# Another order for the stages in front of the attention heads, and second key stacks of 67 rows, copied by ScalarE or GpSimd

## Chip, cores and metric

The kernel is written for one Trainium2 chip and runs on 8 of its cores at once, without communication between them. The time is the device time in microseconds of the slowest core, as the median of several runs. All data are float32. Many operands of TensorE are stored as `float32r`, which rounds them; to keep the precision, such an operand is split into a rounded head and a rest, and the products of heads and rests are summed.

## The reference, cut to what matters

A layer in three parts on x of shape (2, 1024, 128): half a feed-forward block, attention with 16 heads of 64, half a feed-forward block again.

```python
x = x + 0.5 * ffn(layernorm(x))
x = x + attn(layernorm(x))
x = x + 0.5 * ffn(layernorm(x))

def ffn(x):                       # x_prev is x one token earlier, 0 ahead of the first
    xr = mu_r * x + (1 - mu_r) * x_prev
    xk = mu_k * x + (1 - mu_k) * x_prev
    return sigmoid(xr @ W_r.T) * (square(relu(xk @ W_k.T)) @ W_v.T)

def attn(x):                      # 16 heads of 64
    q, k, v = x @ wq.T + bq, x @ wk.T + bk, x @ wv.T + bv
    q, k = rope(q), rope(k)
    s = where(causal, q @ k.T, -inf) / sqrt(64)
    return softmax(s) @ v @ wo.T + bo
```

## The kernel before, in words

Each core handles one batch of 1024 tokens as keys and a quarter of its queries: of each block of 128 tokens the 32 of its own piece and the one ahead of them, so 8 x 33 = 264 queries in three tiles of 88. Tokens lie in eight tiles of 128, and a ninth, the "halo" tile, has the tokens just ahead of each piece. The halo tile is group 0, tokens 0 to 511 are group 1, 512 to 1023 group 2.

Every engine runs its own list in order, written out by hand, and waits on semaphores. The stages are:

1. **Loads.** SP issues all of them in one list (L301 to L318), and later the loads of stacks. Work on SP is strictly in order: what waits there holds up everything behind it.
2. **First feed-forward** for all tokens. For each group VectorE takes statistics (`statistics`, L596), GpSimd computes the reciprocal root (`norm_scale`, L386), VectorE normalises (L606), TensorE transposes (L834), ScalarE copies tokens and shifted tokens out of PSUM (`operands`, L470). TensorE forms keys (L850, L851), gates (L859, L860) and values (L868). ScalarE applies Relu and Sigmoid, VectorE squares and adds to the residual (`update_residual`, L639), and takes the statistics again.
3. **Second normalisation** and transposes, the same way; ScalarE rounds the transposed tokens to heads `xs`, `xq` (L519), VectorE makes the rests (L666), and then the first projection can begin (L920, `project`).
4. **Value and output weights.** Since values aren't normed further, Wv and Wo are multiplied together for each head once (L890), so that each head's output is weights times tokens times this product `VO`. GpSimd prepares Wv first: it takes off one column (L411) and puts `bv` in its place. This waits for `value_weights_loaded`, of which the load of `bv` is the last. The query and key weights are split into head (ScalarE, L492) and rest (GpSimd, L419), a quad of heads at a time.
5. **Projections and rotary embedding.** For each quad of four heads there are three units: queries, keys 0 to 511, keys 512 to 1023. For a unit TensorE fills a bank twice (L920), VectorE multiplies by the rotary tables (`products`, L686), GpSimd adds (L444), ScalarE rounds to a head (L537), GpSimd forms the rest (L448). Unit (0, 2) is done by VectorE instead (`rotate_quickly`). Two quads are done ahead of the heads; the units of quads 2 and 3 are done inside heads 1 to 3 and 5 to 7 (`UNIT_AT`).
6. **Stacks.** SP moves the parts into stacks. `KS` has, in 128 rows, the heads of both halves and the rests of both halves of one attention head's key (four loads of 32 rows, L353), with a ring of five. `KB` has 96 rows: 32 rows of ones (set once, by VectorE, L631), then the heads of the key again (two loads, L356). `QS` and `QB` are the stacks of queries; `QB` has in its first three rows the negative maxima of the three tiles of queries (L732), zeros in the others up to row 31, and the rests of the query from row 32.
7. **Heads.** For each of 16 heads TensorE forms first scores from `KS` and `QS` (L934) and adds the mask (L945); ScalarE and VectorE take running maxima over keys (`begin_max`, L546, and L715), TensorE transposes them (L972), VectorE reduces (L720), TensorE transposes back, and VectorE writes the negated maxima to `QB` (L732). The second scores, `KB` and `QB` (L956), add the missing products and subtract the maximum. Then ScalarE applies Exp (L555), TensorE weighs the tokens (L993), ScalarE copies (L562), TensorE multiplies by `VO` (L1010), and VectorE adds to the result (L747). Ahead of the first of these additions GpSimd adds the bias `bo` (L459).
8. **Second feed-forward** for the core's 264 queries, with filler matmuls (L840) on TensorE ahead of it. Then the output is stored.

The loops overlap by hand: head h's second scores stand beside the weighing of head h - 1 and the first scores of heads h + 1 and h + 2.

## Time and profile before

| | before |
|---|---|
| median of 3 runs | 182.06 us (181.97 to 183.12) |
| profiled execution, span of the slowest core (5) | 180.3 us |
| spans of the 8 cores | 175.5 to 180.3 us |
| TensorE matmuls busy | 144.2 us (80%) |
| VectorE busy | 124.6 us (69%) |
| ScalarE busy | 61.7 us (34%) |
| GpSimd busy | 68.1 us (38%) |
| DMA | 24.16 MB |

The profile comes from one execution. It gives the span from the first to the last instruction of each core; no other time of that execution is shown, and the runs' times, which are a little longer, are of other executions. A busy share is an average over stages with quite different limits, so the stretches, the order of time and the chain of waits are needed beside it. In all rows PE is TensorE's matmul, PEld its weight load, DVE VectorE, ACT ScalarE, POOL GpSimd, SPq the queue of SyncE. A product of plain float32 operands shows as two matmul instructions.

### The profile page before, as it was taken

The numbers are of one execution on the slowest core, as the hardware profiler recorded it, in microseconds if no ns is written. First come the engines' busy times: TensorE is split into PE (matmuls) and PEld (weight loads), VectorE is DVE, ScalarE is ACT, GpSimd is POOL, SyncE is SP. The second block draws the span as 40 slices with busy tenths as digits, with TensorE's granted clock in tenths as the row PEclk, the third lists the DMA queues.
The fourth block names the chain that finished last, engine by engine and source line by source line (L and its number), as shares of the span: only waits on it lengthen the run. The fifth ranks groups of instructions, "written<-read, shape, count | busy, mean of one in ns | idle before, by whom it ended". The sixth has DMA issues, their size and how long they took to land.

```text
span 180.3 us, 2991 instructions; the slowest of 8 cores (175.5 to 180.3 us)
## 1 busy us (share of the span) xinstructions
PE 144.2 (80%) x984; PEld 126.1 (70%) x984; DVE 124.6 (69%) x350; ACT 61.7 (34%) x139; POOL 68.1 (38%) x82
## 2 busy tenths in 40 slices
PE   0169887227826588998899999999999999999890
PEld 0055576116515376987889999999999999999470
DVE  1878735766999586477597888896777666744432
ACT  3043325110341355322434613535444243334020
POOL 3550199241974927330549630828500000000200
PEclk9999999655885855599999999999999999999998
DMA  4999950000249997559998599968498710000001
GB/s 121 231 157 182 308 232 6 0 0 0 59 121 251 218 212 169 141 127 234 246 203 209 136 245 235 211 175 170 114 211 185 174 35 4 0 0 4 0 0 32
DMA packets 12835, 24.16 MB, mean 134 GB/s; under 512 B 2728, under 2 KB 8979, under 8 KB 12435
## 3 DMA queue, kind: packets, MB, share of 16 engines
q1 hardware_dynamic: 12819, 23.96, 56.6%
q8 instruction: 8, 0.13, 0.3%
q14 instruction: 8, 0.07, 0.1%
HBM read 8.93 MB, written 2.43 MB: 63 GB/s over the span
## 4 chain that ended last, share of the span: by engine, by line
PE 53%; DMA 12%; DVE 12%; POOL 9%; SPq 7%; issue 5%; ACT 1%; DVEq 0%
PE PS L993 19%; DMA bv<-in_bv 8%; PE PS L1010 6%; PE PS L956 6%; PE PS L934 6%; PE PS L920 6%; DVE rt L686 4%; DMA KS<-parts_k 3%; PE PS L972 2%; PE PS L840 2%; POOL parts_k L411 2%; POOL rt L444 2%; DVE early L715 2%; DVE rt L697 2%; DVE XN L606 2%
## 5 line engine op out<-in xcount | busy, mean ns | idle before, releaser
L993 PE MATMUL PS<-early,XN 128*128 128x264 f32 (+7 forms) x256 | 46.4, 316 | 0.0
L715 DVE TENSOR_TENSOR early<-PS,early 128x231 f32<-128x231 f32 (+6 forms) x112 | 32.8, 293 | 10.8 <-PE PS L945 8.2
L993 PEld LDWEIGHTS PS<-early,XN 128*128 128x128 f32 x256 | 38.0, 193 | 2.0
L444 POOL TENSOR_TENSOR rt<-rt 128x512 f32<-128x512 f32 (+1 forms) x22 | 23.4, 1085 | 20.5 <-DVE rt L686 20.5
L934 PE MATMUL PS<-QS,KS 128*128 128x264 f32 (+7 forms) x128 | 27.8, 322 | 1.0 <-DMA KS<-parts_k 1.0
L555 ACT ACTIVATE early<-PS 128x496 f32<-128x496 f32 (+1 forms) x48 | 21.0, 504 | 15.3 <-PE PS L956 15.3
L686 DVE SCALAR_TENSOR_TENSOR rt<-PS,b_all,rope_k 128x512 f32<-128x512 f32 x32 | 22.2, 744 | 2.1 <-PE PS L920 1.8
L934 PEld LDWEIGHTS PS<-QS,KS 128*128 128x128 f32 x128 | 21.4, 209 | 2.1 <-DMA KS<-parts_k 1.3
L920 PE MATMUL PS<-xs,ws 128*128 128x512 f32 x48 | 17.2, 494 | 5.1 <-DVE rt L686 5.1
L448 POOL TENSOR_TENSOR parts_k<-rt,parts_k 128x512 f32<-128x512 f32 x14 | 18.0, 1308 | 6.9 <-ACT parts_k L537 6.9
L546 ACT ACTIVATE early<-PS 128x264 f32<-128x264 f32 x16 | 6.3, 392 | 38.5 <-PE PS L945 38.5
L956 PE MATMUL PS<-QB,KB 96*128 96x264 f32 (+7 forms) x128 | 18.7, 292 | 0.4 <-DVE QB L732 0.2
L834 PE MATMUL PS<-ident,XN 128*128 128x128 f32 (+2 forms) x18 | 4.9, 413 | 17.2 <-DVE XN L606 17.2
L956 PEld LDWEIGHTS PS<-QB,KB 96*128 96x128 f32 x128 | 17.3, 208 | 0.7 <-issue 0.6
L920 PEld LDWEIGHTS PS<-xs,ws 128*128 128x128 f32 x48 | 10.6, 241 | 7.6 <-DVE rt L686 5.8
L834 PEld LDWEIGHTS PS<-ident,XN 128*128 128x128 f32 (+2 forms) x18 | 3.1, 206 | 18.3 <-DVE XN L606 11.7
L463 POOL TENSOR_TENSOR var_eps<-mv,eps 88x3 f32<-88x3 f32 x1 | 0.2, 189 | 41.4 <-DVE mv L804 41.4
L1010 PE MATMUL PS<-VO,Y 128*88 128x130 f32 x96 | 15.3, 283 | 0.5 <-ACT Y L562 0.5
L720 DVE TENSOR_REDUCE neg_max<-PS 88x3 f32<-88x384 f32 x16 | 8.8, 552 | 9.3 <-PE PS L972 9.3
L606 DVE TENSOR_SCALAR XN<-X,mv,rstd 128x128 f32<-128x128 f32 (+2 forms) x18 | 9.4, 662 | 6.6 <-POOL rstd L392 6.3
L747 DVE SCALAR_TENSOR_TENSOR XQ<-PS,recip,XQ 88x128 f32<-88x128 f32 x45 | 12.9, 340 | 1.0 <-POOL XQ L459 0.5
L537 ACT ACTIVATE parts_k<-rt 128x512 fp32r<-128x512 f32 x16 | 9.6, 628 | 6.4 <-POOL rt L444 4.2
(106 smaller groups left out, 204.8 us busy)
## 6 DMA issues: line engine op xcount, KB each, us to landing
KS<-parts_k SPq DMA_DIRECT2D x64, 128.0 KB, 2.9
KB<-parts_k SPq DMA_DIRECT2D x32, 128.0 KB, 2.7
q_scratch<-parts_q SPq DMA_DIRECT2D x16, 132.0 KB, 2.4
QS<-q_scratch SPq DMA_DIRECT2D x8, 264.0 KB, 4.4
rope_k<-in_rope_k SPq DMA_DIRECT2D x1, 2048.0 KB, 18.6
QB<-q_scratch SPq DMA_DIRECT2D x4, 264.0 KB, 5.0
rt<-in_w SPq DMA_DIRECT2D x1, 1024.0 KB, 7.0
rope_q<-in_rope_q SPq DMA_DIRECT2D x1, 528.0 KB, 14.8
```

The lines of the kernel that those rows point to most:

```text
L444: pool.tensor_tensor(place[:, 2 * half, :], place[:, 2 * half, :], place[:, 3 - 2 * half, :], ALU.add).then_inc(sums_ready, 1)
L448: pool.tensor_tensor(unit_parts(g, u, 2 + half), place[:, 2 * half, :], unit_parts(g, u, half), ALU.subtract).then_inc(part_rests_ready, 1)
L555: act.activation(PT[:, h % 2, PART_START[part]:PART_START[part] + n], PS[:, bank_of(h, part), 0:n], ACT.Exp).then_inc(exps_ready, 1)
L606: done = dve.tensor_scalar(target[rows, t, :], source[rows, t, :], mv[rows, t, 0:1], rstd[rows, t:t + 1], ALU.subtract, ALU.mult)
L686: dve.scalar_tensor_tensor(out=rt[:, n % 2, 2 * half + k, cols], in0=PS[:, fill_bank(fill), cols], scalar=b_all[:, g, what:what + 1], in1= ...
L715: dve.tensor_tensor(place, PS[:, bank_of(h, part), start:start + cols_of(b)], place, ALU.max).then_inc(max_steps, 1)
L747: dve.scalar_tensor_tensor(out=XQ[:, t, :], in0=bank[:, t, 0:E], scalar=recip[:, h % 2, t:t + 1], in1=XQ[:, t, :], op0=ALU.mult, op1=ALU.a ...
L920: done = pe.matmul(place, weights[:, a, :], tokens[:, b, :], start=(n == 0), stop=(n == 2))
L934: pe.matmul(bank[:, start:start + cols_of(b) + extra(b)], KS[:, slot, b * P:(b + 1) * P], QS[:, h % Q_RING, b * PITCH - extra(b):], start= ...
L956: done = pe.matmul(bank[:, start:start + cols_of(b) + extra(b)], KB[:, slot, b * P:(b + 1) * P], QB[:, h % Q_RING, b * PITCH - extra(b):], ...
L993: done = pe.matmul(PS[:, Y_BANK, b * PITCH:NQ], XN[:, b, :], PT[:, h % 2, col:col + cols_of(b)], start=(b == 0), stop=(b == PARTS[2][-1][0]))
L1010: done = pe.matmul(PS[0:QT, out_bank(h, t), t * OUT_PITCH:(t + 1) * OUT_PITCH], Y[:, h % 2, t * QT:(t + 1) * QT], VO[:, h, :], start=True, ...
```

## The change

It touches nearly everything ahead of the heads, and one stack inside them.

- **Loads.** The 1 MB of query and key weights comes in four loads, each with its semaphore; the key tables come in two. Wv, Wo and `bv` are laid out over 128 partitions (heads 0 to 7 in the lower 64, 8 to 15 in the upper), not over 64.
- **TensorE** starts with 16 filler matmuls of 512 columns, then transposes the halo tile and group 1, two more fillers, keys of groups 0 and 1, and only then transposes group 2. A key product's first matmul waits for the plain copy alone. The value-output products are put between the second transposes.
- **VectorE** mixes the weights ahead of normalising group 2; in the second part the statistics of a group come later than its residual (`measure_again`), and both last normalisations come after all statistics. Its memset of 32 rows of `KB` is gone.
- **GpSimd** sets the filler tile first, does the weight rests of quads 0 and 1 early, and waits for all normalisations (`normalized`, 6) ahead of those of quads 2 and 3. Its memset of `QB` is gone.
- **ScalarE** splits the weights quad by quad between its other work, and issues a one-element Exp ahead of the rotary stage.
- **Second stacks.** `QB` and `KB` now have 67 rows: 64 rows of the key's heads or the query's rests, then three rows of ones or negated maxima. The ones are written once, by a DMA from a small tile. The two loads per head are gone. ScalarE copies rows 0 to 63 of `KS` to `KB` for heads 0 to 3 (`copy_keys`), GpSimd for heads 4 to 15.

The core of the diff:

```diff
-AUX = 32
+AUX = 3
+ACT_COPIES = QUAD
+FILL_START = 16
...
-        KB = sb("KB", [AUX + DK, K_RING, S], F32R)
+        KB = sb("KB", [DK + AUX, K_RING, S], F32R)
-        wvo = parts_k[0:DK, 1, :, :].rearrange("p a n -> p (a n)").rearrange("p (a h e) -> p a h e", a=2, h=H)
+        wvo = parts_k[:, 1, 0:2, :].rearrange("p a (h e) -> p a h e", e=E)
...
# SP
-            sp.dma_start(w_raw, w_in).then_inc(weights_loaded, 16)
+            for g in range(QUADS):
+                sp.dma_start(w_raw[:, g * 4 * P:(g + 1) * 4 * P],
+                             w_in[:, g * 4 * P:(g + 1) * 4 * P]).then_inc(weights_loaded[g], 16)
...
+            for c in range(CHUNKS):
+                cols = slice(c * CHUNK, (c + 1) * CHUNK)
+                sp.dma_start(rope_k[:, :, cols], rope_k_in[:, :, cols]).then_inc(key_tables_loaded[c], 16)
...
+            sp.wait_ge(ones_row_set, 1)
+            sp.dma_start(KB[DK:DK + AUX, :, :].bitcast(F32),
+                         ones[:, :].unsqueeze(1).to_broadcast([AUX, K_RING, S])).then_inc(keys_ones_loaded, 16)
...
-                for a in range(2):
-                    sp.dma_start(KB[AUX + HALF * a:AUX + HALF * (a + 1), slot, :].bitcast(F32),
-                                 parts_k[rows, g % 2, a, :]).then_inc(kb_loaded[slot], 16)
# GpSimd, ahead of the rotations, and in the loop over heads
+            weight_rests(0)
+            weight_rests(1)
+            norm_scale(1, 0, GROUP_TILES[0], rows_of(1, GROUP_TILES[0][0]))
             pool.wait_ge(value_weights_loaded, 48)
...
             norm_scale(1, 1, GROUP_TILES[1], rows_of(1, GROUP_TILES[1][0]))
+            norm_scale(1, 2, GROUP_TILES[2], rows_of(1, GROUP_TILES[2][0]))
+            pool.wait_ge(normalized, 6)
             weight_rests(2)
             weight_rests(3)
...
+                if ACT_COPIES <= h + 2 < H:
+                    slot = (h + 2) % K_RING
+                    pool.wait_ge(k_loaded[slot], 16 * 4 * ((h + 2) // K_RING + 1))
+                    if h + 2 >= K_RING:
+                        pool.wait_ge(shifted, score_no(h + 2 - K_RING, 3))
+                    pool.tensor_copy(KB[0:DK, slot, :], KS[0:DK, slot, :]).then_inc(keys_copied_later, 1)
                 if h == 2:
                     pool.wait_ge(xq_loaded, 16)
# ScalarE
+            operands(0)
+            operands(1)
+            weight_heads(0)
+            relu_of_keys(0)
+            relu_of_keys(1)
+            operands(2)
+            gates(0)
+            weight_heads(1)
+            gates(1)
+            relu_of_keys(2)
+            weight_heads(2)
+            gates(2)
+            weight_heads(3)
+            value_outputs(0)
+            value_outputs(1)
+            token_heads(0)
+            token_heads(1)
+            value_outputs(2)
+            token_heads(2)
+            value_outputs(3)
+            act.activation(warm[:, :], eps[0:1, 0:1], ACT.Exp)
...
+            def copy_keys(h):
+                act.wait_ge(k_loaded[h % K_RING], 16 * 4 * (h // K_RING + 1))
+                act.activation(KB[0:DK, h % K_RING, :], KS[0:DK, h % K_RING, :], ACT.Copy).then_inc(keys_copied, 1)
...
+            copy_keys(0)
             begin_max(0)
             round_unit(*FIRST_UNITS[-2])
+            copy_keys(1)
             begin_max(1)
             for h in range(H):
                 exponentials(h)
                 if h + 2 < H:
                     begin_max(h + 2)
+                if h + 2 < ACT_COPIES:
+                    copy_keys(h + 2)
# VectorE
+            load_and_measure(0)
+            load_and_measure(1)
+            normalize(0, 0, *group(0, 0), X, XN)
+            load_and_measure(2)
+            normalize(0, 1, *group(0, 1), X, XN)
+            mix_weights()
+            normalize(0, 2, *group(0, 2), X, XN)
             square_keys(0)
             square_keys(1)
             update_residual(0)
+            measure_again(0)
             update_residual(1)
             square_keys(2)
+            measure_again(1)
             normalize(1, 0, *group(1, 0), X, XN)
-            normalize(1, 1, *group(1, 1), X, XN)
             update_residual(2)
+            measure_again(2)
+            normalize(1, 1, *group(1, 1), X, XN)
             normalize(1, 2, *group(1, 2), X, XN)
# TensorE
+            pe.wait_ge(filler_set, 1)
+            keep_busy(FILL_START, 7)
+            pe.wait_ge(identity_ready, 1)
+            transpose_group(0, 0)
+            transpose_group(0, 1)
+            keep_busy(2, 7)
             pe.wait_ge(weights_mixed, 4)
             project_keys(0)
             project_keys(1)
+            transpose_group(0, 2)
...
+            multiply_values(0)
+            multiply_values(1)
+            transpose_group(1, 0)
+            multiply_values(2)
+            transpose_group(1, 1)
+            multiply_values(3)
+            transpose_group(1, 2)
```

## Rows read from the trace of the kernel before

**Rows 1.** Spans of all cores: span, mean granted TensorE clock.

```profile
core 2: 175.5 us, clock 0.912
...
core 5: 180.3 us, clock 0.903
```

**Rows 2.** Chain of waits, core 5: start us, duration us, what.

```profile
7.05 14.47 DMA bv<-in_bv
...
41.61 1.01 PE PS L920 x3
...
59.82 0.47 PE PS L934 x2
```

**Rows 3.** Order of time, core 2: start, duration, instruction, idle time before and its releaser.

```profile
16.99 0.20 POOL L409 COPY wv_first<-parts_k 64x16 f32<-64x16 f32 x1 [5.88 <-DMA bv<-in_bv]
...
37.65 1.66 PE L920 MATMUL PS<-xq,ws 128*128 128x264 f32 x6 [1.89 <-issue]
```

**Rows 4.** Stretches, core 5: length, busy us of PE, PEld, DVE, ACT, POOL, clock, DMA, GB/s.

```profile
4.00:8.00 4.00, 0.30 (x1) 0.18 (x1) 2.80 (x19) 0.34 (x3) 1.56 (x4) 1.00 0.94 238
...
12.00:16.00 4.00, 4.00 (x11) 2.10 (x9) 2.99 (x2) 1.07 (x2) 0.00 (x0) 1.00 0.97 154
...
20.00:24.00 4.00, 4.00 (x26) 3.04 (x26) 3.63 (x14) 0.60 (x1) 2.35 (x2) 1.00 0.97 391
42.00:60.00 18.00, 12.04 (x37) 8.66 (x37) 15.83 (x24) 4.24 (x8) 11.85 (x13) 0.69 0.53 128
60.00:77.00 17.00, 13.62 (x71) 12.18 (x71) 10.71 (x28) 7.83 (x14) 9.17 (x8) 0.60 0.77 178
...
96.00:101.50 5.50, 5.50 (x50) 5.38 (x49) 3.68 (x14) 3.00 (x7) 4.88 (x5) 1.00 0.57 140
```

**Rows 5.** Order of time, core 5, front, first normalisation.

```profile
6.56 1.03 POOL L392 TENSOR_TENSOR rstd<-var_eps,neg_half 128x4 f32<-128x4 f32 x1
...
8.80 1.12 PE L834 MATMUL PS<-ident,XN 128*128 128x128 f32 x4 [1.93 <-DVE XN L606]
...
11.23 0.47 DVE L623 TENSOR_SCALAR ffn_w<-ffn_w,mu 128x128 f32<-128x128 f32 x2
```

**Rows 6.** Order of time, core 5, front, first feed-forward on TensorE.

```profile
13.03 2.05 PE L850 MATMUL PS<-early,ffn_w 128*128 128x512 f32 x2
...
19.81 0.97 PEld L868 LDWEIGHTS PS<-ffn_w,early 128*128 128x128 f32 x8 [0.92 <-DVE early L636]
...
20.81 1.02 PE L850 MATMUL PS<-early,ffn_w 128*128 128x512 f32 x2
```

**Rows 7.** Order of time, core 5, front, second half.

```profile
21.01 0.69 DVE L645 SCALAR_TENSOR_TENSOR XN<-PS,XN 128x512 f32<-128x512 f32 x1 [0.23 <-PE PS L868]
...
21.85 4.04 POOL L411 TENSOR_TENSOR parts_k<-parts_k,wv_first 64x2048 f32<-64x2048 f32 x1
...
26.11 1.26 POOL L419 TENSOR_TENSOR ws<-rt,ws 128x512 fp32r<-128x512 f32 x1
26.22 3.70 PEld L890 LDWEIGHTS PS<-parts_k 64*128 64x128 f32 x32 [1.01 <-POOL parts_k L415]
...
29.43 3.03 DVE L606 TENSOR_SCALAR XN<-X,mv,rstd 128x128 f32<-128x128 f32 x4 [0.92 <-POOL rstd L392]
...
33.62 0.60 ACT L519 ACTIVATE xs<-PS 128x512 fp32r<-128x512 f32 x1 [2.72 <-PE PS L834]
```

**Rows 8.** Order of time, core 5, from 37 to 91 us.

```profile
37.66 0.29 POOL L433 CAST ident_bf<-ident 128x128 bf16<-128x128 f32 x1
...
47.46 0.61 PE L920 MATMUL PS<-xq,ws 128*128 128x264 f32 x3
...
54.06 2.44 SPq L353 DMA_DIRECT2D KS<-parts_k  x4
...
86.13 0.49 PE L934 MATMUL PS<-QS,KS 128*128 128x264 f32 x2 [1.02 <-DMA KS<-parts_k]
...
90.01 0.86 DVE L747 SCALAR_TENSOR_TENSOR XQ<-PS,recip,XQ 88x128 f32<-88x128 f32 x3 [0.54 <-POOL XQ L459]
```

More of the change, by code:

```diff
@@ L147, in macaron @@
         xq = sb("xq", [P, 2, NQ], F32R)
+        ones = sb("ones", [AUX, S])
         ws = sb("ws", [P, 2, QUADS, 4 * P], F32R)
@@ L201, in macaron @@
         operands_copied = sem("operands_copied")
+        before_copied = sem("before_copied")
         weights_mixed = sem("weights_mixed")
@@ L393, in norm_scale @@
                                    ALU.pow).then_inc(rstd_ready, 1)
-            for g in range(3):
+            norm_scale(0, 0, GROUP_TILES[0], rows_of(0, GROUP_TILES[0][0]))
+            pool.memset(ones[:, :], 1.0).then_inc(ones_row_set, 1)
+            for g in (1, 2):
                 norm_scale(0, g, GROUP_TILES[g], rows_of(0, GROUP_TILES[g][0]))
-            pool.memset(QB[0:AUX, :, :].bitcast(F32), 0.0).then_inc(aux_set, 1)
-            pool.memset(filler[:, :].bitcast(F32), 0.0).then_inc(filler_set, 1)
             pool.memset(XT3[:, 0:1], 0.0).then_inc(before_first_set, 1)
@@ L504, in gates, with value_outputs @@
                                ACT.Sigmoid).then_inc(sigmoids_ready, 1)
-            relu_of_keys(0)
-            relu_of_keys(1)
-            gates(0)
-            gates(1)
-            relu_of_keys(2)
-            gates(2)
-            for g in range(QUADS):
+            def value_outputs(g):
                 act.wait_ge(vo_summed, g + 1)
@@ L649, in update_residual, with measure_again, token_rests @@
                                   ALU.add).then_inc(residual_updated, 1)
+            def measure_again(g):
+                tiles, rows = group(1, g)
                 dve.wait_ge(residual_updated, g + 1)
                 statistics(1, g, tiles, rows, X)
-            square_keys(0)
-            square_keys(1)
-            update_residual(0)
-            update_residual(1)
-            square_keys(2)
-            normalize(1, 0, *group(1, 0), X, XN)
-            normalize(1, 1, *group(1, 1), X, XN)
-            update_residual(2)
-            normalize(1, 2, *group(1, 2), X, XN)
-            for g in range(3):
-                n = BLOCKS if g == 0 else CHUNK
+            def token_rests(g):
                 dve.wait_ge(token_heads_ready, g + 1)
                 dve.wait_ge(query_heads_ready, g + 1)
+                n = BLOCKS if g == 0 else CHUNK
                 dve.tensor_tensor(xs[:, 1, GROUP_COLS[g]], PS[:, g, 0:n], xs[:, 0, GROUP_COLS[g]].bitcast(F32),
@@ L669, in _ @@
                                   ALU.subtract).then_inc(query_rests_ready, 1)
+            load_and_measure(0)
[5 more added lines that the diff above has]
+            normalize(0, 2, *group(0, 2), X, XN)
+            square_keys(0)
+            square_keys(1)
+            update_residual(0)
+            measure_again(0)
+            update_residual(1)
+            square_keys(2)
+            measure_again(1)
+            normalize(1, 0, *group(1, 0), X, XN)
+            update_residual(2)
+            measure_again(2)
+            normalize(1, 1, *group(1, 1), X, XN)
+            normalize(1, 2, *group(1, 2), X, XN)
+            for g in range(3):
+                token_rests(g)
             def products(g, u, half):
@@ L870, in project_values, with multiply_values @@
                 done.then_inc(ffn_values_ready, 1)
+            def multiply_values(g):
+                if g == 0:
+                    pe.wait_ge(value_weights_ready, 3)
+                if g >= 2:
+                    pe.wait_ge(vo_ready, g - 1)
+                for k in range(QUAD):
+                    half, n = divmod(QUAD * g + k, H // 2)
+                    rows = slice(DK * half, DK * (half + 1))
+                    done = pe.matmul(PS[:, 4 + g % 2, k * E:(k + 1) * E], wvo[rows, 0, n, :], wvo[rows, 1, n, :],
+                                     start=True, stop=True)
+                done.then_inc(vo_summed, 1)
+            pe.wait_ge(filler_set, 1)
[4 more added lines that the diff above has]
+            keep_busy(2, 7)
             pe.wait_ge(weights_mixed, 4)
```

146 lines of the change are left out of this document (67 added, 79 removed).

## The prediction

> **What bounds the kernel now.** I read the spans of all cores first, then the chain of waits, then the order of time, then the table of stretches. The slowest core is 4.8 us behind the fastest [rows 1], and the chain says where that comes from: on core 5 it starts with the landing of `bv` at 21.52 (7.05 + 14.47) and reaches the first projection at 41.61 [rows 2] over GpSimd's subtraction on `wvo` and the second normalisation. On core 2 `bv` was there at 16.99 and the first projection began at 37.65 [rows 3]: 4.6 us less of landing are 4.0 us at the projection and 4.8 us of span. From the first projection to the end it is 180.3 - 41.6 = 138.7 us on core 5 and 137.8 on core 2, so what the front gains arrives at the end nearly whole.
>
> Behind 41.6 lie three stages. From 42 to 60 VectorE is busy 15.83 of 18.00 us and TensorE 12.04 at a mean clock of 0.69: the rotary products on VectorE bound it. From 60 to 77 the clock is 0.60 and no engine is always busy. From 96 on TensorE has no gap (5.50 of 5.50) at clock 1.00, and bounds [rows 4].
>
> **The front, step by step, on core 5.** Unmoved: GpSimd's power for the first 512 tokens ends at 6.56 + 1.03 = 7.6, four tiles are normalised in 1.2, TensorE transposes from 8.80 [rows 5]. Then, new:
> - VectorE mixes the weights (two of 0.47 for each pair) right behind these tiles, 8.8 to 9.8 instead of from 11.23 [rows 5], and normalises the third group by 11.0. Its memset of `KB` goes; it lay beside matmuls, so I count nothing for it.
> - TensorE transposes to 9.9; ScalarE's first copy (0.60 for 512 columns [rows 7]) is done at 10.5, and the first key matmul no longer waits for the second copy. The key products are four instructions, and two took 1.02 at 20.81 but 2.05 at 13.03 [rows 6]: there the array was slow, at the lower of its two levels by that factor. The 16 fillers are issued from about 1.2, when TensorE had nothing else but the halo transpose. At full clock the keys take 1.8 and end at 12.3.
> - Transposes of the third group 0.7 (13.0), halo gates 0.6, sixteen gate instructions at the rate of the eight in 1.0 to 1.2 [rows 6] 2.1 (15.7), values 0.4 + 1.2 (17.3), third keys 1.7 (19.0), gates 1.7 (20.7), values 1.1 (21.8). ScalarE's copies and VectorE's squares for each lie inside these.
> - VectorE next: residual 0.69 + 0.69 [rows 7] and statistics 1.2 give 24.4, then two groups of four normalisations. Four take 1.2 when GpSimd is quiet, but 3.03 at 29.43 beside GpSimd's `ws` subtractions [rows 7]. GpSimd's new wait for `normalized` 6 keeps these apart: 26.8. Queued behind that wait are two subtractions of 1.26 [rows 7] (29.3), two casts, and the memset of ones; VectorE's products want the first two at 30, so the wait costs nothing by less than 1 us.
> - The 32 value-output matmuls (about 3.9; their weight loads 3.70 [rows 7]) fit between 21.8 and 27.1 in the waits for normalisation; last transposes to 27.8; ScalarE 0.60 + 0.27 (28.7), VectorE's two rests 1.0 (29.7). For some eight hand-overs between engines I add 0.8: **first projection 30.5 instead of 41.6, -11.1 us.**
>
> This needs `bv` by about 19, as GpSimd then needs 0.2 + 2.0 + 0.2 before 21.8 (4.04 for 2048 columns [rows 7], now 1024 on twice the partitions). Ahead of `bv` are 2.8 MB. With all DMA engines busy the rate is 238 GB/s from 4 to 8 us, 154 from 12 to 16, and 391 from 20 to 24 [rows 4]; the slow stretch is that of wv and wo on 64 partitions, the fast one that of rope_k on 128. 1.4 MB are left at 8 us: at 238 GB/s they are in by 14, at 154 by 17.3, and if nothing gets better, at 21.5. I take 14 to 17, which hides it, because both full-width stretches are fast. The three more issues on SP ahead of it (0.43 each in the text's order) come to 1.4 us, earlier than the data.
> The Trainium skill (SBUF — State Buffer, Door 1: the DMA port swizzle) says that partitions 0 to 63 reach only 8 of 16 DMA ports, hence half the bandwidth; the rates above agree. By its rule the new layout doubles the rate of wv and wo.
>
> **Between front and heads.** The first three instructions of the first fill took 1.01 at 41.61 [rows 2], three of the same 0.61 at 47.46 [rows 8]; with a warm array that and the next give -0.5. `copy_keys(0)` stands in front of `begin_max(0)` on ScalarE, and VectorE's maxima wait for that. Price: 0.60 for 512 columns, so 1.0 to 1.2. Head 0's loads are issued from 54.06 [rows 8] and were in by 59.82, when the first scores began without a wait [rows 2]; the scores are ready at 60.3. +0.2 (0 to +0.6). The other three copies fall where ScalarE waits for scores. SP issues four loads of 0.61 per head instead of six: four heads save 5 us of SP, and the x1 copies, the queries of quad 1 and the keys of head 4 behind them move up. That ends TensorE's wait of 1.02 for `KS` at 86.13 [rows 8]: -1.0. Next late is GpSimd: the copy for head 4 is queued ahead of the bias addition for which VectorE already waits 0.54 at 90.01 [rows 8]. The trace has no 64x1024 copy on GpSimd. From below: 16 columns take 0.20 [rows 3], 128 take 0.29 [rows 8], so 0.8 ns a column and 1.0 for all; from above, the two-input 1.26 for 512, so 2.5. I take 1.0, since the copy has one input as those two. VectorE's maxima of head 4 come late by it, with 0.2 of slack: +0.8 (0 to +2.3).
> The Trainium skill (GPSIMD Engine Reference, on which engine to use) has GpSimd near line rate with one input and about twice as slow with two; the two slopes here agree. By it too the price is the low end.
>
> **The heads.** The second scores have the same columns with 67 rows of keys, not 96. Weight loads set their pace, and 32 loads of 64 rows took 3.70, eight of 128 rows 0.97 [rows 6, 7]: 0.116 and 0.121 each, so rows don't count: 0. GpSimd is busy 4.88 of 5.50 us from 96 on [rows 4], in the worst heads; a copy of 1.0 still lets the last unit of a quad reach ScalarE before its exponentials, one of 2.5 not: 0 (to +1.2). The KB loads (4 MB) go from DMA engines that nobody waits for there: 0. The table load for Exp moves from one wait into another: 0. The tail stays.
>
> **Sum.** -11.1 - 0.5 + 0.2 - 1.0 + 0.8 = -11.6. Span 180.3 becomes 168.7. The page has no other time of the profiled execution; the median of the runs, 182.06, is 1.8 above that span, which I carry: **170.5 us.**
>
> **Rivals.**
> - `bv` stays late: the slow rate is the memory's, eight cores loading at once. For it: the 154 GB/s are those of every core's first loads. Against: 391 on the same core 8 us later. At 21.5, `wvo` is ready at 24.1 and the first projection comes 1.8 later: 172.3. Chance 0.15.
> - The clock stays low in the new front, as TensorE has some 2 us of holes from the fillers to 10.5. By rows 6 the keys then take 3.4 instead of 1.8, and transposes and gates 1 more: +2.6, 173.1. Chance 0.12.
> - GpSimd's copies cost 2.5: +1.5 at head 4 and +1.2 in the quads: 173.2. Chance 0.08.
> - The clock is high in the first heads, where it was 0.60. TensorE's 13.62 busy us from 60 to 77 [rows 4] hold some 5 us where it is the last to finish, and half of them go: -2.5, 168.0. Chance 0.10.
> - Slower than before: GpSimd becomes the bound of heads 4 to 10, where rotations cost it 13 us in the 26 us of a quad and four copies join them. It decides from a copy of over 3.2 us, and eats the whole gain at about 6. At 6.5 that is 184. Rows 3, 7 and 8 speak against it. Chance 0.02.
> - The chain isn't shortened: another load, such as rope_k in pieces of 2 KB rows behind the same queue, lands at 40 where VectorE waits for it: 181. Chance 0.02.
> The forecast has the rest, 0.51.
>
> **Numbers.** The first three rivals in pairs reach 175; the high clock without the hand-overs gives 167. Range 167 to 175. A difference under 1% can't be told from none here. Faster by over 1%: forecast and four rivals, 0.95 after rounding down for what I haven't seen; within 1%: 0.02; slower: 0.03.
>
> **What would show it.** First projection at 30 to 31 on all cores and spans within 2 us of each other; `bv` landed before 17; granted clock high until then and key matmuls of 1.0 a pair; no `KS` wait at head 4; GpSimd's copies near 1.0; still 5.5 us for a head without a unit. I am wrong if the first projection comes after 33, or if more than 140 us follow it.

## The result, and the profile after

The changed kernel took **173.45 us** (median of four runs, 171.15 to 187.86; two of the four runs were disturbed, and all ratios and intervals of this document, unlike the medians, leave such runs out) against 182.59 us for the kernel before on the same chip: a ratio of 0.943, interval [0.934, 0.953]. The forecast was 170.5 us with a range of 167 to 175. The profiled run took 172.63 us, 1.8 above its span, as assumed.

The spans of all cores after (span, mean granted TensorE clock):

```profile
core 0: 170.8 us, clock 0.900
core 1: 170.1 us, clock 0.900
core 2: 168.7 us, clock 0.907
core 3: 168.7 us, clock 0.898
core 4: 170.7 us, clock 0.900
core 5: 167.0 us, clock 0.927
core 6: 168.9 us, clock 0.909
core 7: 167.7 us, clock 0.928
```

They lie 3.8 us apart, less than the 4.8 of [rows 1], but not within 2. Over the eight cores the first projection came at 39.9 us before (37.65 to 41.61) and at 29.7 after (28.20 to 31.56). From it to the end it took 138.6 before and 139.4 after, as means. So the front gave 10.2 us, and 0.8 of them were lost behind it. When x arrives differs between cores and executions, by up to 3 us; from the start of VectorE's statistics on x to the first projection it took 34.4 us before and 24.8 after, as means.

The front of core 0, the slowest, in order of time (start, duration, instruction, idle time before it and its releaser):

```profile
4.72 1.46 PE L893 MATMUL PS<-filler 128*128 128x512 bf16 x6
...
10.49 1.72 PE L899 MATMUL PS<-early,ffn_w 128*128 128x512 f32 x2
12.01 1.91 PE L901 MATMUL PS<-early,ffn_w 128*128 128x512 f32 x2
...
18.36 1.02 PE L899 MATMUL PS<-early,ffn_w 128*128 128x512 f32 x2
...
19.44 0.59 POOL L428 COPY wv_first<-parts_k 128x8 f32<-128x8 f32 x1
20.11 1.90 POOL L430 TENSOR_TENSOR parts_k<-parts_k,wv_first 128x1024 f32<-128x1024 f32 x1
...
26.98 1.11 DVE L647 TENSOR_SCALAR XN<-X,mv,rstd 128x128 f32<-128x128 f32 x4 [0.41 <-POOL rstd L404]
...
28.17 2.50 POOL L419 TENSOR_TENSOR ws<-rt,ws 128x512 fp32r<-128x512 f32 x2 [1.23 <-DVE XN L647]
...
31.56 1.66 PE L984 MATMUL PS<-xq,ws 128*128 128x264 f32 x6 [1.89 <-POOL ws L419]
```

What to see: `bv` is no longer waited for here (the copy at 19.44 has no wait), the subtraction on twice the partitions takes 1.90 instead of the 4.04 of [rows 7], and the last four normalisations take 1.11 instead of 3.03, as GpSimd's `ws` subtractions now begin behind them. The two key products took 1.72 and 1.91: the granted clock was 0.50 from 11 to 14 us although fillers ran up to 6.2 us. The third pair took 1.02 with the clock high. (The releaser printed in the last line isn't what the projection waited for: it needs `ws` of quad 0, which was ready at 12.8, and VectorE's rests of the query tokens, which end at 31.46.) On the seven other cores the first pair was fast as well, as on core 5:

```profile
9.61 1.12 PE L899 MATMUL PS<-early,ffn_w 128*128 128x512 f32 x2
10.57 1.02 PE L901 MATMUL PS<-early,ffn_w 128*128 128x512 f32 x2
```

Core 1's chain of waits still begins with `bv`, which lands at 18.26 (21.52 on core 5 before [rows 2]), and has its last transposes at the low clock. So have cores 0 to 4 (1.11 each, at a granted clock of 0.50), while cores 5 to 7 take 0.66 for them; these three have the first projection 23.7 us behind their statistics on x, the other five 24.7 to 26.2. Core 1:

```profile
7.41 10.85 DMA bv<-in_bv
18.59 1.91 POOL parts_k L430
20.80 2.05 PE PS L929 x16
...
27.46 1.04 PE PS L887 x4
28.51 1.89 issue
30.40 1.01 PE PS L984 x3
```

Two stretches of core 0 (length, busy us of PE, PEld, DVE, ACT, POOL, granted clock, DMA share, GB/s), to be held against 154 GB/s in [rows 4]:

```profile
12.00:16.00 4.00, 4.00 (x19) 2.42 (x18) 0.69 (x1) 1.95 (x5) 0.78 (x1) 0.71 1.02 344
16.00:20.00 4.00, 4.00 (x25) 2.79 (x24) 2.37 (x6) 0.97 (x2) 2.52 (x4) 1.00 1.02 279
```

And where the 0.8 us went, at head 3 of core 0:

```profile
77.25 1.45 POOL L460 TENSOR_TENSOR parts_q<-rt,parts_q 128x264 f32<-128x264 f32 x2 [6.65 <-ACT parts_q L569]
78.65 1.03 POOL L474 CAST KB<-KS 64x1024 fp32r<-64x1024 f32 x1
79.65 1.00 POOL L477 TENSOR_TENSOR XQ<-XQ,bo 88x384 f32<-88x384 f32 x1
...
80.76 0.86 DVE L797 SCALAR_TENSOR_TENSOR XQ<-PS,recip,XQ 88x128 f32<-88x128 f32 x3 [1.46 <-POOL XQ L477]
```

The 0.54 us for which VectorE waited in [rows 8] are 1.46 now, and the step from the second scores of head 3 to those of head 4 grew from 7.03 to 8.00 us on every core. The step before it fell from 7.5 (mean; 8.7 and 8.3 on cores 4 and 5, where the `KS` wait was) to 7.01 everywhere.

### The profile page after: what moved, and what is told of

Read it like the earlier page. It is cut to its first block, busy times and chain, and to the rows that moved or that the text cites. A ratio compares the mean times of both kernels' runs of the same rounds, so it can differ in the third digit from the quotient of the medians.

```text
span 170.8 us, 3025 instructions; the slowest of 8 cores (167.0 to 170.8 us)
## 1 busy us (share of the span) xinstructions
PE 148.1 (87%) x1001; PEld 127.2 (74%) x1002; DVE 116.3 (68%) x349; ACT 65.3 (38%) x144; POOL 77.5 (45%) x94
## 4 chain that ended last, share of the span: by engine, by line
PE 65%; DVE 15%; POOL 7%; DMA 5%; issue 4%; ACT 2%; SPq 1%; DVEq 0%; POOLq 0%
PE PS L1060 21%; PE PS L1023 8%; PE PS L1077 6%; PE PS L998 6%; DVE rt L738 5%; PE PS L984 5%; PE PS L1039 3%; DVE early L767 3%; PE PS L893 3%; DMA X<-in_x 2%; DMA KS<-parts_k 2%; DVE rt L749 2%; POOL parts_q L460 2%; PE PS L901 2%; PE PS L899 2%
## 5 line engine op out<-in xcount | busy, mean ns | idle before, releaser
L1060 PE MATMUL PS<-early,XN 128*128 128x264 f32 (+7 forms) x256 | 46.9, 319 | 0.0
L767 DVE TENSOR_TENSOR early<-PS,early 128x231 f32<-128x231 f32 (+6 forms) x112 | 32.8, 293 | 11.1 <-PE PS L1009 5.8
L1060 PEld LDWEIGHTS PS<-early,XN 128*128 128x128 f32 x256 | 38.5, 195 | 2.0
L984 PE MATMUL PS<-xs,ws 128*128 128x512 f32 x48 | 16.1, 467 | 5.2 <-DVE rt L738 5.1
L1023 PE MATMUL PS<-QB,KB 67*128 67x264 f32 (+7 forms) x128 | 18.7, 291 | 0.4 <-DVE QB L782 0.2
L1023 PEld LDWEIGHTS PS<-QB,KB 67*128 67x128 f32 x128 | 17.3, 208 | 0.6 <-issue 0.6
L984 PEld LDWEIGHTS PS<-xs,ws 128*128 128x128 f32 x48 | 9.8, 226 | 7.9 <-DVE rt L738 6.1
L474 POOL CAST KB<-KS 64x1024 fp32r<-64x1024 f32 x12 | 12.3, 1038 | 6.8 <-DMA KS<-parts_k 6.8
L481 POOL TENSOR_TENSOR var_eps<-mv,eps 88x3 f32<-88x3 f32 x1 | 0.2, 189 | 28.2 <-DVE mv L857 28.2
L460 POOL TENSOR_TENSOR parts_q<-rt,parts_q 128x264 f32<-128x264 f32 x8 | 5.8, 751 | 12.9 <-ACT parts_q L569 12.9
L1077 PEld LDWEIGHTS PS<-VO,Y 128*88 128x88 f32 x96 | 11.1, 158 | 0.7 <-ACT Y L599 0.6
```

Source lines behind the costliest of these rows:

```text
L460: pool.tensor_tensor(unit_parts(g, u, 2 + half), place[:, 2 * half, :], unit_parts(g, u, half), ALU.subtract).then_inc(part_rests_ready, 1)
L474: pool.tensor_copy(KB[0:DK, slot, :], KS[0:DK, slot, :]).then_inc(keys_copied_later, 1)
L767: dve.tensor_tensor(place, PS[:, bank_of(h, part), start:start + cols_of(b)], place, ALU.max).then_inc(max_steps, 1)
L984: done = pe.matmul(place, weights[:, a, :], tokens[:, b, :], start=(n == 0), stop=(n == 2))
L1023: done = pe.matmul(bank[:, start:start + cols_of(b) + extra(b)], KB[:, slot, b * P:(b + 1) * P], QB[:, h % Q_RING, b * PITCH - extra(b):], ...
L1060: done = pe.matmul(PS[:, Y_BANK, b * PITCH:NQ], XN[:, b, :], PT[:, h % 2, col:col + cols_of(b)], start=(b == 0), stop=(b == PARTS[2][-1][0]))
```

## The experiments

All times are medians; ratios are to the kernel before on the same chip, with the interval (it took 182.4 to 182.8 us there, but 185.5 beside e9 to e11, so these are best read by their ratios); "first projection" and "rest" (from there to the end of the span) are means over the eight cores of the profiled run, and "slowest" is the latest first projection. "Behind x" is the time from the start of VectorE's statistics on x to the first projection, as mean and least; it leaves out when x landed, which no kernel here changes.

| kernel | us | ratio | first projection (slowest) | behind x (least) | rest |
|---|---|---|---|---|---|
| before | 182.59 | | 39.9 (41.6) | 34.4 (32.9) | 138.6 |
| changed | 173.45 | 0.943 [0.934, 0.953] | 29.7 (31.6) | 24.8 (23.7) | 139.4 |
| e1 bias first | 173.25 | 0.949 [0.943, 0.955] | 30.2 (34.1) | 24.9 (23.7) | 138.3 |
| e2 no fillers | 174.81 | 0.960 [0.956, 0.963] | 32.1 (33.4) | 26.8 (26.5) | 139.4 |
| e3 half width | 180.13 | 0.988 [0.983, 0.993] | 35.5 (37.9) | 30.5 (27.2) | 139.9 |
| e4 KB by DMA | 174.06 | 0.955 [0.950, 0.961] | 29.6 (33.2) | 24.5 (23.7) | 139.0 |
| e5 before, full width | 179.45 | 0.983 [0.980, 0.986] | 37.6 (39.0) | 32.2 (31.6) | 138.8 |
| e6 warm front | 173.03 | 0.945 [0.938, 0.953] | 30.1 (33.5) | 24.9 (24.4) | 138.5 |
| e7 warm front and fills | 172.89 | 0.951 [0.944, 0.959] | 30.7 (34.3) | 25.5 (24.4) | 138.1 |
| e8 no quiet wait | 176.37 | 0.967 [0.961, 0.973] | 31.6 (34.3) | 26.4 (25.6) | 139.5 |
| e9 bv loaded earlier | 172.51 | 0.951 [0.941, 0.960] | 30.4 (31.7) | 25.2 (23.7) | 138.5 |
| e10 e6 with e9 | 172.66 | 0.948 [0.943, 0.952] | 30.0 (33.1) | 24.9 (24.4) | 138.3 |
| e11 e7 with warm heads | **169.54** | 0.929 [0.922, 0.936] | 29.8 (30.3) | 24.8 (24.4) | 135.4 |
| e12 warm heads only | 172.09 | 0.942 [0.938, 0.946] | 29.7 (32.0) | 24.5 (23.7) | 137.1 |

**e3 and e5: which part of the front's gain is the layout's.** e3 has the changed kernel's order with `wv`, `wo` and `bv` on 64 partitions again; e5 is the kernel before with the full-width layout alone.

```diff
-        wvo = parts_k[:, 1, 0:2, :].rearrange("p a (h e) -> p a h e", e=E)
-        bv = sb("bv", [P, H // 2])
+        wvo = parts_k[0:DK, 1, :, :].rearrange("p a n -> p (a n)").rearrange("p (a h e) -> p a h e", a=2, h=H)
+        bv = sb("bv", [DK, H])
```

> The changed kernel with Wv, Wo and bv on 64 partitions again, as before the change (one column block of 2048 to subtract instead of 1024). All else stays. Theory A (the half-width loads are slow and hold the front): bv lands at 17 to 21.5 as before, GpSimd's subtraction takes 3.6 to 4.0 instead of 1.9, the first projection comes 2.0 to 4.5 later on most cores, span +2 to +4. Rival B (the order alone took bv off the chain and the rate is the memory's): bv lands where it lands in the changed kernel, the first projection within 1 us later, all of it from the longer subtraction.

> The kernel before with one part of the change alone: Wv, Wo and bv on 128 partitions. Order of the stages, stacks and all else as before. Theory A (the half-width loads hold up bv, and the layout is the main gain): bv is there at 15 to 18 instead of 17 to 21.6, the subtraction takes 1.9 instead of 3.6 to 4.0, the first projection comes at 33 to 36 instead of 37.7 to 41.6, span -4 to -6. Rival B (the layout only helps together with the new order, since in the old order the rest of the chain takes over): -1 to -3.

e3 on core 0: GpSimd in order of time, then the two stretches that answer to those above.

```profile
21.36 0.19 POOL L428 COPY wv_first<-parts_k 64x16 f32<-64x16 f32 x1 [3.60 <-DMA bv<-in_bv]
21.63 3.60 POOL L430 TENSOR_TENSOR parts_k<-parts_k,wv_first 64x2048 f32<-64x2048 f32 x1
```

```profile
12.00:16.00 4.00, 4.00 (x31) 2.95 (x29) 0.94 (x2) 2.77 (x6) 1.98 (x2) 1.00 1.05 224
16.00:20.00 4.00, 4.00 (x27) 3.04 (x26) 2.93 (x9) 1.15 (x3) 0.76 (x3) 1.00 0.98 175
```

With 64 partitions the engines of the DMA are as busy (1.05 and 0.98) and move 224 and 175 GB/s instead of 344 and 279; over all cores it is 150 to 228 GB/s from 12 to 16 us against 328 to 367. As the same eight cores load at once in both, this speaks against the rival that the memory sets the slow rate. GpSimd waits for `bv` again and then works 3.60 instead of 1.90. The Trainium skill (SBUF — State Buffer, Door 1: the DMA port swizzle) has 64 partitions reach half of the ports; the ratio here is 0.63 to 0.65, so the trace agrees in direction; the stretches hold other transfers too. In the first projection the layout gives 2.3 us in the old order (39.9 to 37.6), the order 4.4 in the old layout (39.9 to 35.5), and both together 10.2. Behind x it is 2.1, 3.9 and 9.5. ("The order" stands here for all of the change but the layout.) So 3.5 us belong to neither alone, by either count: the new order asks for `wvo` at 22 us, and the old layout doesn't have it by then; in the old order, by my reading, other work stands ahead of the products that use an early `wvo`. The first projection of e3 is 5.8 us later than in the changed kernel, more than the 2.0 to 4.5 expected; e5 gained 2.3 us, as its rival said, and not the 4 or more of its theory.

**e8: GpSimd's wait for the normalisations taken away.**

```diff
-            pool.wait_ge(normalized, 6)
```

> The changed kernel without GpSimd's wait for all normalisations ahead of the weight rests of quads 2 and 3. Theory (GpSimd's two-input work slows VectorE's normalisation beside it): the last four normalisations take 2.2 to 3.0 us instead of 1.11, the first projection comes 1 to 1.9 later, span +1 to +2. Rival (they run side by side; VectorE was slow before for another reason): 1.1 us, no change of the span, or earlier by the products' wait for the rests.

```profile
24.37 2.50 POOL L419 TENSOR_TENSOR ws<-rt,ws 128x512 fp32r<-128x512 f32 x2
24.45 3.15 DVE L646 TENSOR_SCALAR XN<-X,mv,rstd 128x128 f32<-128x128 f32 x4 [0.41 <-POOL rstd L404]
...
27.65 1.12 PE L886 MATMUL PS<-ident,XN 128*128 128x128 f32 x4 [1.81 <-DVE XN L646]
```

Beside GpSimd's subtractions, which keep their 2.50 us, the same four normalisations take 3.15 instead of 1.11. TensorE's last transposes wait 1.81 for them, and the first projection comes 1.9 us later (1.5 behind x); the median is 2.9 us longer, the ratio 0.967 against 0.943. The wait is worth its place although it idles GpSimd for 1.23 us. The Trainium skill (SBUF — State Buffer, Who interferes with whom) says that where a VectorE instruction uses the ports that it shares with GpSimd, the one that starts later is blocked for the other's whole instruction; the rows agree: one normalisation takes 1.29 beside a subtraction of 1.28 that began 0.08 us ahead of it, and GpSimd loses nothing.

**e2: the fillers of the front taken away**, all 18.

```diff
-            keep_busy(FILL_START, 7)
...
-            keep_busy(2, 7)
```

> The changed kernel without the 16 fillers at its start and the 2 ahead of the first keys. Theory A (the fillers bring the clock up for the first feed-forward): the key products of group 1 take 3.3 us on all cores, not 1.7 on some of them, and the first projection comes at 30.5 to 31.6 everywhere, where it now comes at 28.2 to 31.6; span of the slowest core +0 to +1. Rival B (the fillers do little since TensorE idles for 3 us behind them and the clock falls again): first projections within 0.5 us of now on each core. Rival C (order and loads were all of the gain and fillers delay something): earlier.

Now the first key products are slow on all cores (2.07 and 1.91 on core 0), the first projection is 2.4 us later (2.0 behind x), and so is the end of the slowest core, where the theory had 0 to 1. The median is 1.4 us longer, the ratio 0.960 against 0.943. The profile prints a granted clock of 1.00 for this stretch, as it does from 12 to 16 us in [rows 4] and for the first fillers of the changed kernel, which come 0.43 us apart and then 0.21. So ahead of the first fall that a trace shows, the durations tell the level, and the printed clock doesn't.

**e1: the bias addition ahead of the rotation and the key copy** on GpSimd at head 2.

```diff
+                if h == 2:
+                    pool.wait_ge(xq_loaded, 16)
+                    pool.tensor_tensor(XQ[:, :, :], XQ[:, :, :], bo[:, :].unsqueeze(1).to_broadcast([QT, QTILES, E]),
+                                       ALU.add).then_inc(xq_ready, 1)
                 if h - 1 in UNIT_AT:
                     rotate(*UNIT_AT[h - 1])
...
-                if h == 2:
-                    pool.wait_ge(xq_loaded, 16)
...
```

> The changed kernel with one line moved: GpSimd adds the bias to XQ ahead of its rotation and key copy in head 2, not behind them. Theory (the bias addition queued behind the key copy holds VectorE's first output addition, and through it the maxima of head 4): the step from the second scores of head 3 to those of head 4 falls from 8.00 us to 7.0, as in the kernel before, on all cores, and the span by 1.0. Rival (the step is long for the copy of head 4 itself or for the keys' load): it stays at 8.0.

```profile
81.21 0.86 DVE L797 SCALAR_TENSOR_TENSOR XQ<-PS,recip,XQ 88x128 f32<-88x128 f32 x3
```

VectorE's accumulation has no wait any more; head 3 to head 4 takes 7.02 on all cores, and the rest is 138.3 instead of 139.4. The medians don't show it: in the profiled run x landed at 6.53 us on core 5, whose key products then ran at the low clock (2.05) and whose first projection came at 34.12.

**e4: the second stacks by DMA again**, 67 rows each, no copies on ScalarE and GpSimd.

```diff
-                    pool.tensor_copy(KB[0:DK, slot, :], KS[0:DK, slot, :]).then_inc(keys_copied_later, 1)
...
+                for a in range(2):
+                    sp.dma_start(KB[HALF * a:HALF * (a + 1), slot, :].bitcast(F32),
+                                 parts_k[rows, g % 2, a, :]).then_inc(kb_loaded[slot], 16)
```

> The changed kernel with the second key stack loaded by two DMAs per head again (still 67 rows), no copies on ScalarE or GpSimd. Theory A (taking the loads off SP ended the wait for KS at head 4 and cost 1.0 at the bias addition): the wait for KS of about 1 us at head 4 is back on the cores that are early, the step from head 3 to head 4 is 7.0; the two about cancel: span -0.5 to +1.5. Rival B (the copies are worth several us through a freer SP and freer DMA engines): +3 or more.

```profile
73.01 0.50 PE L993 MATMUL PS<-QS,KS 128*128 128x264 f32 x2 [1.02 <-DMA KS<-parts_k]
```

The waits for `KS` come back (1.0 to 1.3 on cores 0, 2 and 5; head 2 to 3 takes 7.5 to 8.5 on five cores and 7.73 instead of 7.01 in the mean), and head 3 to 4 is 7.03 again. Projection to head 0 stays at 25.0 (25.1 with the copy), so `copy_keys(0)` costs nothing. The new stacks save 0.7 in one step and pay 1.0 in the next; with e1's order they save 0.7.

**e6 and e7: the clock kept high.** e6 is e1 with 22 fillers at the start, three behind the halo transpose, three ahead of `multiply_values(3)` and six behind the last transpose. e7 adds fillers ahead of fills 5 to 9 and nine behind the first scores of head 0.

```diff
-FILL_START = 16
+FILL_START = 22
+FILL_BEFORE = {5: 1, 6: 1, 7: 3, 8: 2, 9: 16}
```

> The changed kernel with the bias addition first, and more fillers on TensorE in the front: 22 at the start instead of 16, 3 behind the halo transpose, 3 ahead of the last value-output products, 6 behind the last transpose. Theory (the spread of the first projection over the cores, 28.2 to 31.6, comes from the clock in the front and from the landing of x): the granted clock stays high up to the first projection on all cores and it comes at 28.0 to 30.0, 22.7 to 24 after the landing of x; span of the slowest core 1 to 3 less than with the bias alone. Rival (the fillers stand in front of transposes and delay them where the clock is low all the same): no gain, or +1.

> As the one with more fillers in the front, and fillers in the gaps of the projections too: 1, 1, 3, 2 and 16 ahead of fills 5 to 9, 3 behind the last, 9 behind the first scores of head 0. Theory (the low clock in heads 0 and 1 costs 3 us, since the work there is bound by TensorE in turns with others): heads 0 to 2 shrink from 5.9 and 8.6 to 9.7 to about 5.5 and 7, span -2 to -3 against the front fillers alone. Rival (VectorE and ScalarE pace this stage, and the clock falls all the same in gaps between): 0 to +2, as fillers delay real products.

In e6 the key products took 1.1 and 1.0 on all cores, and the last transposes 0.66 on seven. The first projection of these seven came at 29.0 to 30.3; core 4, with x at 6.85, had it at 33.53, and that core sets the time. There the granted clock was 0.50 from 27 us on, and the fillers themselves stood in front:

```profile
30.44 1.11 PE L887 MATMUL PS<-ident,XN 128*128 128x128 f32 x4
31.35 2.53 PE L893 MATMUL PS<-filler 128*128 128x512 bf16 x6
```

On core 0 these six took 1.46. So of core 4's delay 1.0 to 2.4 us are x, and some 2 us are the low clock (26.7 behind x, 24.4 to 25.1 on the others). The expected gain of 1 to 3 us didn't come: the ratio is 0.945 against 0.949 of e1, with overlapping intervals. One reason is in the table: with these fillers no core gets below 24.4 behind x, where the best cores of e1 and of the changed kernel have 23.7. The fillers cost about 0.65 us where the clock is high anyhow, and as a mean e6 and e1 are level (24.9).

e7 shows that the first fills don't gain: projection to head 0 is 24.8 us with a high clock, 24.8 in e6 without these fillers and 25.1 in the changed kernel, as VectorE's products pace them. And it left heads 0 to 2 as slow as before, the clock having fallen near 57 us. This is what its rival said.

**e9 and e10: `wv`, `wo` and `bv` loaded ahead of the weights of quads 2 and 3**, on e1 and on e6.

```diff
             for g in range(QUADS):
+                if g == 2:
+                    for n, source in enumerate((wv_in, wo_in)):
+                        sp.dma_start(wvo[:, n, :, :], source).then_inc(value_weights_loaded, 16)
+                    sp.dma_start(bv[:, :], bv_in).then_inc(value_weights_loaded, 16)
                 sp.dma_start(w_raw[:, g * 4 * P:(g + 1) * 4 * P],
...
-            for n, source in enumerate((wv_in, wo_in)):
-                sp.dma_start(wvo[:, n, :, :], source).then_inc(value_weights_loaded, 16)
-            sp.dma_start(bv[:, :], bv_in).then_inc(value_weights_loaded, 16)
```

> The wide value weights and bv are loaded ahead of the projection weights of quads 2 and 3 and of b_all (three transfers fewer in front of bv), on top of the bias addition moved ahead (e1). Theory, bv still ends on the chain of some cores: in the changed kernel GpSimd waited for bv on cores 1, 5 and 6 only (0.8 to 1.3 us), so bv lands 1 to 2.5 us sooner, no core waits for it any more, the first projection of those cores comes 0.5 to 1.3 us sooner and the mean over cores 0.3 sooner; median 172.6, ratio to before 0.942 to 0.948, barely apart from e1 (173.25). Rival, the order of the loads is free to choose only within the sum of bytes: the 1 MB of value weights ahead delays the raw weights of quads 2 and 3, ScalarE's rounding of them and the mixing behind it, and the first projection comes 0.5 to 1 us later, median 174. Rival, bv's landing already hides behind the variance and rstd work wherever x is late: no change, 173.2.

> The same loads order with the longer filler run at the start and the fillers in front of multiply_values(3) and behind the last transpose (e6), so that TensorE's granted clock is high through the front. If clock and bv are the two things left in the front besides x: keys at 1.0 on all cores, no GpSimd wait for bv, first projection 28.5 to 29.5 on cores whose x lands before 5, up to 33 where x lands after 6; median 172.0, ratio 0.940 to 0.946, the fastest run near 170.5. If the landing of x alone sets the slowest core: median 173, as e6 (173.03), because some core has a late x in most runs.

No core waits for `bv` any more in either kernel, yet the first projection is where it was (30.4 against 30.2 of e1, 30.0 against 30.1 of e6), and the intervals of the ratios overlap. So what was left of `bv`'s wait was for the most part hidden by other work: in the changed kernel cores 5 and 6 waited 0.98 and 0.80 us for `bv` and still had their first projection 23.7 us behind x, as core 7 without such a wait. What the early loads remove is the rare late case, as on core 6 of e7, where GpSimd waited 2.52 us for a `bv` that landed at 20.2, and the first projection came last, at 34.27. In e10 x landed at 6.27 on core 7, the last transposes took 1.12 at the low clock, and its first projection is the last one, at 33.12.

**e11 and e12: the clock kept high through head 0.** e11 is e7 with nine more fillers, e12 the changed kernel with these nine and the nine behind the first scores of head 0, and nothing else.

```diff
             first_scores(1, 0)
+            keep_busy(4, 4)
             max_rows(0)
...
+                if h == 0:
+                    pe.wait_ge(products_ready, 2 * FIRST_FILLS)
+                    keep_busy(3, Y_BANK)
                 if h + 1 < H:
                     transpose_max(h + 1)
+                if h == 0:
+                    keep_busy(2, Y_BANK)
```

> e7 (fillers through the front and the first fills) with nine more fillers in head 0: four ahead of max_rows(0), three ahead of transpose_max(1), two behind it. In e7 the clock was high from 30 to 51 us and fell near 57, and head 1 to 2 still took about 9. Theory, heads 1 and 2 are slow because TensorE runs them at the low clock (eight second scores 1.89 instead of 1.0, first scores 0.76 instead of 0.46): with the clock kept high to 62 us head 1 to 2 shortens from 9 to 7.5 and the span behind the first projection by 1.5 to 2 us (138.1 to 136.5). Rival, these heads wait for the key and query stacks and for VectorE's maxima: the step stays at 9 within 0.3, the waits of TensorE grow by what its work shrinks, and the span behind the first projection stays at 138.1. Rival, the fillers stand in the way themselves: 0.5 to 1 us longer.

> The changed kernel with the eighteen fillers of heads 0 and 1 alone (nine behind the first scores of head 0, four ahead of max_rows(0), three ahead of and two behind transpose_max(1)), and nothing else: front, first fills and the place of the bias addition as in the changed kernel. Theory, the low clock from head 0 to head 2 is a price of its own, whatever the clock did before: head 1 to 2 falls from 8.1 to 9.7 to 6.1 us on all cores, the span behind the first projection from 139.4 to 136.5, median 170.5, ratio to before 0.930 to 0.938. Rival, the clock must already be high when these heads begin, which the fillers of the first fills saw to in the kernel before this one: head 1 to 2 stays above 7.5 on some cores, and the median is 172 to 173. Rival, fewer cores in the slow first scores only: head 0 to 1 stays at 5.9 and nothing but head 1 to 2 moves; the median is then 171.2.

Where the clock falls, on core 0 of the changed kernel (granted 1.00 from 50 to 51 us, 0.50 from 52 on):

```profile
53.73 0.87 PE L1039 MATMUL PS<-ident,early 128*88 128x128 f32 x3 [2.33 <-DVE early L767]
```

The same two stretches of core 0, of the changed kernel and of e11:

```profile
56.00:62.00 6.00, 5.20 (x28) 4.51 (x27) 4.67 (x13) 3.54 (x7) 2.74 (x3) 0.50 0.44 125
62.00:68.00 6.00, 6.00 (x28) 5.68 (x28) 2.67 (x9) 1.89 (x4) 2.21 (x2) 0.50 0.67 148
```

```profile
56.00:62.00 6.00, 4.97 (x36) 3.67 (x35) 4.50 (x12) 4.22 (x9) 4.61 (x4) 1.00 0.41 115
62.00:68.00 6.00, 5.76 (x47) 5.35 (x46) 4.31 (x13) 2.90 (x6) 2.78 (x4) 1.00 1.03 226
```

At clock 0.50 TensorE is busy 6.00 of 6.00 us for 28 matmuls: it is the bound. At 1.00 it does 47 in 5.76. The eight second scores, first in the changed kernel (core 2), then in e11 (core 0):

```profile
55.25 1.89 PE L1023 MATMUL PS<-QB,KB 67*128 67x264 f32 x8
```

```profile
60.05 1.06 PE L1027 MATMUL PS<-QB,KB 67*128 67x264 f32 x8 [0.21 <-DVE QB L783]
```

Head 1 to 2 falls from 9.06 us in e7 (8.45 to 9.67) to 6.08 on all cores, and the rest from 138.1 to 135.4, both more than the theory had. e12 gets the same step (6.07 to 6.48) whatever the clock was in the front, but keeps 8.00 at the bias addition; and core 6 took 28.2 us from the first projection to head 0 (25.8 in the changed kernel), as the nine fillers there ran at the low clock and head 0's transposes stood behind them:

```profile
50.75 4.00 PE L893 MATMUL PS<-filler 128*128 128x512 bf16 x9
54.55 0.85 PE L1039 MATMUL PS<-ident,early 128*88 128x128 f32 x3
```

At the high clock the nine take 2.10. So e12's rest fell by 2.3 us, and its time doesn't show it: the ratio is 0.942 against 0.943 of the changed kernel, where 0.930 to 0.938 was expected. e11 is the fastest kernel of the study: its six runs took 167.89 to 170.58 us, each less than any run of the kernel before or of the changed one (171.15 at best), and its ratio (0.929) is apart from e7's (0.951); its interval still overlaps that of the changed kernel at the edge.

## Why the prediction was right, and where not

The time was inside the range and the mechanism in the main the one forecast, though not every step of it. On the slowest core the span fell by 9.5 us (180.3 to 170.8) where the sum has 11.6. Term by term:

- **Front, -11.1 to 30.5.** Measured 31.56 on the slowest core and 29.7 in the mean: -10.1 between the slowest cores, -10.2 between the means. On core 0 the key products at the low clock cost 1.5 us (3.63 against 2.14 on core 5), more than the 1.1 that is missing. The rival of the low clock named that place; it took one core, not all. The median is near that rival's 173.1 as well; this is no sign for it, as its 1.6 us on the keys fell on core 0 alone. What was cold on more cores, 0 to 4, are the last transposes. The 30.5 came out near the mean partly by luck: core 5, for which it was worked out, had x at 5.05 then, so the sum says 25.4 behind x, and where the clock stayed high it took 23.7. From the last transposes to the projection it was 1.9 us, where the sum has 2.7 with its hand-overs; the low clock and the late x of other cores made up for that. The steps for VectorE (1.11 for four normalisations, quiet) and GpSimd (1.90) were right, and e8 shows the price of the wait's absence.
- **`bv` landed by 14 to 17.** It landed between 15.2 and 18.3; three cores still waited, 0.8 to 1.3 us. The rate was taken as 238 GB/s at best and was 344 and 279, but on core 5 only 143 from 8 to 12 us. Fast enough to clear the chain of most cores; e9 gained nothing in the mean.
- **First fills at full clock, -0.5: this step failed.** Projection to head 0 went from 24.8 to 25.1. On core 0 the first six matmuls took 1.66, as on core 2 in [rows 3]; and where the clock was high (e7) the stage still took 24.8. VectorE was the bound, as [rows 4] had said, and I had subtracted TensorE's time beside it.
- **`copy_keys(0)`, +0.2.** The row is there (1.06), the cost isn't: e4 without it has the same 25.0.
- **`KS` wait gone, -1.0.** Gone on all cores: worth 1.3 on core 5, the slowest of before, 1.7 on core 4, and 0.5 in the mean. The x1 copies and the head-4 keys moved up, as e4 shows by undoing it.
- **GpSimd's copy ahead of the bias addition, +0.8.** The copy takes 1.04 (1.0 taken), the step grew by 0.97 on every core. The cause is e1's: with the addition first it is 7.02. The sum should have compared this with the `KS` term over all cores: -0.5 and +1.0.
- **Heads, 0.** Right: 67 rows or 96 load in the same time (eight weight loads 0.98 in either kernel), the copies hide in the quads, and a head without a unit takes 5.46.
- **Spans within 2 us: wrong, 3.8.** The landing of x (4.5 to 5.4 us here, 6.85 in e6) passes through to the first projection, and the clock in the front adds to it: the last transposes were cold on five cores, and the forecast had the clock high to the end of the front. Runs of one kernel differ by the same 2 to 3 us in their slowest core.

The rival "the clock is high in the first heads" (168.0, chance 0.10) didn't come true by itself, as the clock was 0.50 there again. Its price was about right: I took 2.5 us; head 1 to 2 lost 3.0 from e7 to e11, and 2.8 from the changed kernel to e12.

## What to carry to other kernels

A new order and a new layout can be worth more together than the sum of both, so test each alone and see which deadline the other one moves. Where TensorE is busy all of a stretch at half the granted clock, fillers into the gaps ahead of that stretch can pay (one head step fell by 3.0 us for nine more of them in e11, by 2.8 for eighteen in e12); where another engine is busy throughout, the same fillers give nothing. Fillers aren't free: where the clock is low when they start, they take twice as long, and what stands behind them waits (4.00 us for nine on core 6 of e12). Compare fronts from the landing of their input, as its arrival differs by more than most changes give. On an in-order queue, a copy that is cheap by itself costs what stands behind it: put the short work that another engine waits for first.

## What the runs showed of the hardware

- The same four normalisations on VectorE take 1.11 us alone and 3.15 beside GpSimd's two-input subtractions, which stay at 2.50.
- With `wv` and `wo` loaded into 64 partitions, all cores moved 150 to 228 GB/s from 12 to 16 us with their DMA engines fully busy (e3); into 128, 328 to 367.
- A 4 KB transfer behind 2.8 MB on the same queue landed 6.9 to 10.9 us after its issue, not in step with its size.
- On core 0 of the changed kernel TensorE's granted clock was 0.50 from 56 to 68 us in a stretch where the array was busy 11.20 of 12.00 us; with fillers in the gaps ahead of it it was 1.00. That it was low all through this nearly full stretch is what I hadn't expected. The fall came ahead of it, where the array waits, as for 2.33 us ahead of head 0's transposes; that these gaps are the cause is borne out by e12, which filled them and changed nothing else.
- Nine filler matmuls of 512 columns in bf16 took 2.10 us at a granted clock of 1.00 and 4.00 at 0.50 (e12, cores 1 and 6).
- A cast of 64 x 1024 elements on GpSimd takes 1.04 us, one of the same shape on ScalarE 1.06.
